# Second expert stage: tokens gathered by a slot map from one-hot matmuls, output sums gathered and scattered per expert

## Chip, cores and metric

The kernel runs on one core of one Trainium2 chip. The metric is the device time of one execution in microseconds (us). TensorE (PE) multiplies matrices, VectorE (DVE) and ScalarE (ACT) work elementwise, GpSimd (POOL) works elementwise and issues the DMAs whose rows are picked by an index, SyncE (SP) issues all other DMAs.

## What is computed

Two layers, each a cross attention and a mixture of experts, on x of 8 x 256 tokens with 256 channels; all matrices are float32. The change lies in the second expert layer, which works on all 2048 tokens at once:

```
logits = x @ wr;  probs = softmax(logits)             # x: 2048 normed token rows
top1, top2 = the two best of 8 experts per token
loc1 = place of the token among those that chose top1 first
loc2 = the same for second choices, counted after all first ones
keep a choice only where loc < C = 512                # 8 experts x 512 slots
t1, t2 = the two probabilities, scaled to sum 1
buf[expert, loc] = x                                  # rows put into slots
h = relu(buf @ w1 + b1);  y = (h @ w2 + b2) * 0.8     # 256 -> 1024 -> 256 channels
moe = t1 * y[top1, loc1] + t2 * y[top2, loc2]
out = x + moe                                         # x here: the residual
```

## The kernel before

Everything before the second expert stage is left alone by the change, but for two stores: first attention layer, first expert layer (`expert_rounds` with layer 0), then `attention_rounds_12` for the second and third attention. The third attention runs in turns, one batch of 256 tokens per step; in each turn SP loads stacked query and key parts for a later turn (L515), and, with a last small load (L491), the negated row maxima on which PE's next scores wait (`shifted`). DVE leaves the normed router rows in `XNall` (L907), POOL the residual in `Xall` (L668).

The second expert stage has these steps.

- **Routing** (DVE, L1258 to L1329): softmax over 16 x 8 logits, the two best experts, and with two matmuls (L1618, L1619) running counts, so that each token gets its place in its expert (`LOC`, L1299). For each of the two choices a chain of small operations makes `IDX`, the slot's row number (L1314).
- **Scatter** (POOL, L696): 32 indirect DMAs, each with 128 token rows of 257 floats (the last one is the token's number), into the DRAM buffer `expert_inputs`. It had been filled with zeros during the first expert stage (L562).
- **Slots in** (SP, L594 and L600): when all 32 scatters have landed (`s_scat`), the 512 slots of experts 0 and 1 are loaded into `ZS`, later those of expert e + 2.
- **Experts** (PE): `turn_inputs` transposes the 512 rows (L1575) and ACT writes them scaled to `ZT` (L824); `hidden` (L1589) multiplies by W1 through four PSUM banks, which ACT empties (L816, it needs the bias `B1S`); `outputs` (L1600) multiplies by W2, one tile of 128 slots at a time into one of four banks. PE's order is: hidden of expert e + 1, then outputs 0 to 3 of e, with the transposes of e + 2 ahead of output 3.
- **Outputs out**: DVE adds the bias `B2B` (L1246), POOL scatters each tile of 128 rows to the DRAM buffer `outputs_by_token` by destinations that DVE makes from the slot's token number (L1221 to L1226, L707). That buffer too had been zeroed (L566).
- **Sum** (L605 to L614, L1334 to L1342): when all is scattered, SP loads the buffer back in 8 DMAs (L609), DVE adds both choices with their gates to `Xall` (L1338, 32 operations), SP stores the result in four parts (L613).

W1, W2 and the biases of expert e + 2 are loaded by SP as soon as PE, and for the biases DVE, is through with those of e (`load_expert`, L587, L588).

Of the kernel before, what the change touches and what calls it, by code (L numbers as in the profile page):

```python
# [4 lines left out]
F32 = mybir.dt.float32  # L5
# [7 lines left out]
P = 128  # L13
# [23 lines left out]
DST_STEPS = 4  # L37
HEAD_STEPS = 2 * (2 + 3)
FIRST_STEPS = PICK_STEPS + 4 + 4 + 6
ROUTE_STEPS = FIRST_STEPS + 1 + 6  # L40
# [133 lines left out]
def bass_two_layer_cross_attention_moe(  # L174
# [6 lines left out]
    zbuf = nc.dram_tensor("expert_inputs", [NE * SLOT, C + 1], F32, kind="Internal").ap()  # L181
    decay_rows = nc.dram_tensor("decay_rows", [KDEC, 2, T], BF16, kind="Internal").ap()
    parked = nc.dram_tensor("query_key_parts", [2 * NPART, P, CT * T], BF16, kind="Internal").ap()
    gbuf = nc.dram_tensor("outputs_by_token", [2 * NB * T, C], F32, kind="Internal").ap()

    with ExitStack() as ctx:
# [8 lines left out]
        XNall = sb("XNall", [P, NT, C + 1])  # L195
# [60 lines left out]
        ZS = [carve(YALL, 1536 * r, ST, C + 1) for r in range(2)]  # L256
        ZT = [carve(YALL, 3072 + 1024 * r, CT, SLOT) for r in range(2)]
        YS = [carve(YALL, 5120 + 1024 * r, ST, C) for r in range(2)]
# [11 lines left out]
        GOT = [carve(XINT, 4096 * w, NT, C) for w in range(2)]  # L270
# [48 lines left out]
        ZERO = sb("ZERO", [P, C + 1])  # L319
# [4 lines left out]
        IDXF = sb("IDXF", [P, 2, NT])  # L324
        IDX = sb("IDX", [P, 2, NT], U32)
        FIRSTS = sb("FIRSTS", [P, NE])
        DST = sb("DST", [P, 2, ST])
        DSTI = [sb(f"DSTI{r}", [P, ST], U32) for r in range(2)]
# [25 lines left out]
        g_copy = sem("router_input_kept")  # L354
# [44 lines left out]
        s_zs = [sem(f"slot_rows_in{r}") for r in range(2)]  # L399
# [6 lines left out]
        s_zero = sem("expert_inputs_cleared")  # L406
# [3 lines left out]
        s_scat = sem("tokens_scattered")  # L410
        s_gzero = sem("outputs_by_token_cleared")
        v_dst = sem("destination_step")
        s_ysc = [sem(f"expert_output_scattered{r}") for r in range(2)]
        s_got = [sem(f"outputs_loaded{g}") for g in range(4)]
        v_out = sem("output_rows_ready")
        s_out = sem("output_stored")
# [29 lines left out]
        def _(sp):  # L446
# [33 lines left out]
            def body(t, lp, la, ls, lc, lo):  # L480
# [37 lines left out]
                else:  # L518
                    next_slot_rows()

# [41 lines left out]
            sp.dma_start(zbuf.rearrange("(p k) c -> p k c", p=P), ZERO[:, :].unsqueeze(1).to_broadcast([P, NE * SLOT // P, C + 1])).then_inc(s_zero, 16)  # L562
# [3 lines left out]
            sp.dma_start(gbuf.rearrange("(p k) c -> p k c", p=P), ZERO[:, 0:C].unsqueeze(1).to_broadcast([P, 2 * NT, C])).then_inc(s_gzero, 16)  # L566
# [14 lines left out]
            half = NE // 2  # L581

            def load_expert_1(m, par):
                e = 2 * m + par - NE
                load_expert(e, m, par, 1)
                held(v_y, ST * (2 * m + par - 1))
                sp.dma_start(B1S[par], b1[e]).then_inc(s_b12[par], 16)  # L587
                sp.dma_start(B2B[par], b2[e].partition_broadcast(P)).then_inc(s_b12[par], 16)  # L588

            def load_slots(m, par):  # L590
                e = 2 * m + par - NE
                held(p_h, use0(1, 2 * m + par - 1 - 1) + CT)
                held(v_dst, DST_STEPS * (2 * m + par - 1 - NE))
                sp.dma_start(ZS[par], zbuf.rearrange("(e a p) c -> e p a c", e=NE, p=P)[e]).then_inc(s_zs[par], 16)  # L594

            load_expert_1(half, 0)
            load_expert_1(half, 1)
            held(s_scat, 16 * 2 * NT)
            for par in range(2):
                sp.dma_start(ZS[par], zbuf.rearrange("(e a p) c -> e p a c", e=NE, p=P)[par]).then_inc(s_zs[par], 16)  # L600
            with sp.Fori(half + 1, 2 * half) as m:
                for par in range(2):
                    load_slots(m, par)
                    load_expert_1(m, par)
# [1104 lines left out]
```

## Time and profile before

| | |
|---|---|
| median of 3 runs | 1379.25 us (1378.94 to 1380.98) |
| the profiled execution | 1382.15 us, its span 1380.0 us |
| PE busy | 1132.5 us, 82% |
| DVE busy | 624.2 us, 45% |
| ACT, POOL busy | 410.7 us, 271.2 us |
| mean granted TensorE clock | 0.93 |
| chain that ended last | PE 64%, DVE 16%, issue 8%, DMA 5%, ACT 3%, POOL 3% |

The span goes from the first to the last instruction. The chain that ended last is followed back from the last instruction, at each step to what released it; its shares say which engine the time of the whole span is made of, and its pieces in order of time say the same of one stretch. "Issue" is time in which an engine waited for nothing that the profile shows.

### The profile page before, as it was taken

The page shows a single profiled execution, that of the slowest core. Times are in us where ns is not written, and L with a number is a line of the kernel's source. Part 1 is how long each engine was busy: PE and PEld are TensorE (multiplying, and loading weights), DVE is VectorE, ACT ScalarE, POOL GpSimd, SP SyncE. Part 2 cuts the span into 40 slices and gives each one's busy share as a digit, 9 for nine tenths or more (in the row PEclk, how much of TensorE's full clock was granted, in tenths as well). Part 3 has the DMA queues.
Part 4 walks back from the last instruction along what each step waited for, and adds up shares of the span by engine and source line. Part 5 has one row for each costly group of instructions (what it writes and reads, how often), then busy time and mean ns, then how long its engine had stood idle before and what let it go on. Part 6 is the DMA issues. An engine that isn't in the chain of part 4 may idle for free.

```text
span 1380.0 us, 18608 instructions
## 1 busy us (share of the span) xinstructions
PE 1132.5 (82%) x6488; PEld 744.8 (54%) x6488; DVE 624.2 (45%) x2243; ACT 410.7 (30%) x557; POOL 271.2 (20%) x215
## 2 busy tenths in 40 slices
PE   3798998669999998689899888888875059999992
PEld 2355655424676667556666665455543026667771
DVE  4578777460111012366666667876785100001014
ACT  2243453213111210234333444444532012221210
POOL 5333341000000000311221222223301621111111
PEclk9799999879999999789999999999996569999996
DMA  6744322190112253645542223432222412323415
GB/s 180 159 114 114 98 70 71 46 241 31 61 61 94 89 170 59 156 118 127 128 118 79 70 70 91 105 84 70 72 70 65 152 48 81 110 96 99 140 45 198
DMA packets 99289, 139.78 MB, mean 101 GB/s; under 512 B 15980, under 2 KB 81526, under 8 KB 99204
## 3 DMA queue, kind: packets, MB, share of 16 engines
q1 hardware_dynamic: 96132, 131.46, 34.5%
q0 software_dynamic: 3072, 7.22, 1.5%
q8 instruction: 49, 0.80, 0.3%
q14 instruction: 36, 0.29, 0.1%
HBM read 101.33 MB, written 37.92 MB: 101 GB/s over the span
## 4 chain that ended last, share of the span: by engine, by line
PE 64%; DVE 16%; issue 8%; DMA 5%; ACT 3%; POOL 3%; SPq 1%; DVEq 0%; POOLq 0%; ACTq 0%
PE PTT L1589 16%; PE PS L1600 8%; PE PS L1365 6%; PE PO L1424 5%; DVE JUNK L1067 4%; PE PM L1600 4%; PE PO L1600 4%; PE PTT L1409 4%; PE PM L1444 3%; PE PS L1388 3%; DVE MX L1062 3%; PE PTT L1559 2%; POOL expert_inputs L696 2%; PE PTT L1407 2%; ACT XINT L760 2%
## 5 line engine op out<-in xcount | busy, mean ns | idle before, releaser
L760 ACT ACTIVATE XINT<-PTT 128x1024 f32<-128x1024 f32 x160 | 160.9, 1024 | 114.1 <-PE PTT L1409 65.4
L1388 PE MATMUL PS<-STK 96*128 96x256 bf16 x768 | 142.8, 286 | 57.3 <-DVE MX L1067 26.9
L624 POOL TENSOR_TENSOR RSTD<-VE,POWH 128x2 f32<-128x2 f32 x48 | 34.3, 715 | 639.5 <-DVE VE L902 639.1
L1409 PE MATMUL PTT<-STK 99*128 99x256 bf16 (+1 forms) x768 | 137.3, 276 | 15.2 <-ACT XINT L760 11.6
L1388 PEld LDWEIGHTS PS<-STK 96*128 96x128 bf16 x768 | 56.8, 99 | 140.7 <-DVE MX L1067 57.1
L1067 DVE CUSTOM_DVE_ANT_0 JUNK<-PS,XINT 128x256 bf16<-128x256 f32 x256 | 95.4, 418 | 55.0 <-PE PS L1388 54.6
L1589 PE MATMUL PTT<-YALL,WREG 128*128 128x512 f32 x256 | 114.3, 603 | 2.4 <-issue 2.2
L1600 PE MATMUL PS<-WREG,STK 128*128 128x256 f32 x512 | 113.1, 379 | 0.0
L1589 PE MATMUL PTT<-XINT,WREG 128*128 128x512 f32 (+1 forms) x256 | 111.1, 592 | 0.8 <-issue 0.8
L1067 DVE CUSTOM_DVE_ANT_0 JUNK<-PS,YALL 128x256 bf16<-128x256 f32 x256 | 94.1, 418 | 31.4 <-issue 23.1
L1600 PEld LDWEIGHTS PS<-WREG,STK 128*128 128x128 f32 x512 | 97.3, 190 | 19.1 <-issue 6.7
L1365 PE MATMUL PS<-WREG,WQKV 128*128 128x256 f32 x384 | 93.0, 397 | 12.2 <-ACT WREG L738 9.7
L1409 PEld LDWEIGHTS PTT<-STK 99*128 99x128 bf16 (+1 forms) x768 | 73.2, 99 | 50.2 <-ACT XINT L760 20.0
L1062 DVE TENSOR_REDUCE MX<-PS 128x2 f32<-128x512 f32 x128 | 83.2, 671 | 34.3 <-PE PS L1388 34.1
L1424 PE MATMUL PO<-XINT,VA 128*32 128x256 f32 x1280 | 88.6, 396 | 0.7 <-DVE WREG L947 0.7
L1365 PEld LDWEIGHTS PS<-WREG,WQKV 128*128 128x128 f32 x384 | 74.8, 200 | 25.1 <-issue 12.5
L1221 DVE TENSOR_SCALAR DST<-cfs,FIRSTS 128x4 f32<-128x4 f32 x8 | 1.8, 229 | 188.8 <-PE PS L1600 188.8
L814 ACT ACTIVATE STK<-PTT 128x512 f32<-128x512 f32 x64 | 38.2, 597 | 156.0 <-PE PTT L1589 156.0
L1589 PEld LDWEIGHTS PTT<-YALL,WREG 128*128 128x128 f32 x256 | 48.8, 193 | 63.4 <-issue 57.0
L1238 DVE COPY YALL<-PS 64x256 f32<-64x256 f32 (+1 forms) x32 | 13.5, 422 | 151.7 <-PE PS L1600 151.5
L1589 PEld LDWEIGHTS PTT<-XINT,WREG 128*128 128x128 f32 x256 | 48.6, 190 | 59.8 <-issue 59.5
L671 POOL TENSOR_TENSOR WREG<-WREG,QKP 128x1024 f32<-128x1024 f32 x24 | 52.3, 2177 | 130.6 <-ACT QKP L722 112.0
(166 smaller groups left out, 1650.9 us busy)
## 6 DMA issues: line engine op xcount, KB each, us to landing
WREG<-in_w SPq DMA_DIRECT2D x32, 1024.0 KB, 5.9
query_key_parts<-QKP SPq DMA_DIRECT2D x24, 768.0 KB, 3.7
STK<-query_key_parts SPq DMA_DIRECT2D x96, 192.0 KB, 3.8
STK<-query_key_parts SPq DMA_DIRECT2D x96, 128.0 KB, 3.7
STK<-query_key_parts SPq DMA_DIRECT2D x96, 64.0 KB, 3.9
expert_inputs<-ZERO SPq DMA_DIRECT2D x1, 4112.0 KB, 22.3
YALL<-expert_inputs SPq DMA_DIRECT2D x8, 514.0 KB, 3.8
WREG<-in_ctxT SPq DMA_DIRECT2D x16, 256.0 KB, 3.4
```

The costliest lines, as they stand in the source:

```text
L671: nc.gpsimd.tensor_tensor(QKFLAT, QKFLAT, QKP[0], ALU.subtract).then_inc(g_split, 1)
L760: nc.scalar.activation(PT[lc][pr % 4].rearrange("p h a t -> p (h a t)"), PTT[pr % 2][:, :, :].rearrange("p h k -> p (h k)"), ACT.Exp).then ...
L814: ins = nc.scalar.activation(ht[:, par, f, :], src, ACT.Gelu)
L1062: ins = nc.vector.tensor_reduce(MX[:, a, 2 * hp:2 * hp + 2], bank, AX.X, ALU.max)
L1067: ins = nc.vector.tensor_tensor_reduce(out=JUNK[:, a, h], in0=bank[:, h, :], in1=BMK[t.next().par][:, 0, a, :] if ls == 0 else DECAY[:, a, :],
L1365: ins = mm(bk[:, mt * T:(mt + 1) * T], WQKV[r][:, w, a, mt * P:(mt + 1) * P], src[:, a, :], start=(a == 0), stop=(a == CT - 1))
L1388: ins = mm(bk[:, h * T:(h + 1) * T], QS[q.par][0:KSTK, 2 * hp + h, a * P:(a + 1) * P], KS[q.par][0:KSTK, 2 * hp + h, :], start=True, stop= ...
L1409: ins = mm(bk[:, a, :], KS[t.par][0:rows, 2 * pr + h, a * P:(a + 1) * P], QS[t.par][0:rows, 2 * pr + h, :], start=(lc == 2 or (lc == 1 and ...
L1424: ins = mm(PO[32 * g:32 * g + 32, 0:T], VA[t.par][:, a, 4 * j + g, :], PT[lc][(2 * j + g // 2) % 4][:, g % 2, a, :], start=(a == 0), stop= ...
L1444: ins = mm(PM[:, a * C:(a + 1) * C], OT[:, i, a * P:(a + 1) * P], WO[lo % 2][:, i, :], start=(i == 0), stop=(i == PAIRS - 1))
L1589: ins = mm(PTT[j // 2][:, j % 2, :], W1[par][:, c, f * P:(f + 1) * P], rhs, start=(c == 0), stop=(c == CT - 1))
L1600: ins = mm(bk[:, 0:C], ht[:, par, f, st * P:(st + 1) * P], W2[par][:, f, :], start=(f == 0), stop=(f == FT - 1))
```

## The change

- A **slot map** takes the place of the scatter into `expert_inputs`. Each choice's slot is split into a place in a tile of 128 (`LOWN`) and a number of the tile, 0 to 31 (`HIGHN`). DVE makes one-hot matrices of both (`OHL`, `OHH`), PE sums over all 32 groups of 128 choices the product of the one with the other weighted by the token's number (L1649), so that PSUM holds for each of 4096 slots the number of its token. DVE turns it into row numbers to read (`ROWI`, empty slots read row 0) and to write (`DSTI`, empty slots out of bounds).
- The normed rows (`normed_rows`) and the residual (`out`) are stored to DRAM, one batch per turn of the third attention (L536, L538).
- POOL **gathers** the rows of each expert from `normed_rows`, 128 at a time, straight into `ZS`, with a semaphore for each tile.
- The **gates by slot** (`GSLOT`) come from a second run of the same matmuls (L1655), after the first expert's hidden.
- The **running sums**: for each expert POOL gathers the rows of `out` that its tokens have (`GR`), DVE adds the expert's output times the gate (L1251), POOL scatters the sums back to `out`. The gathers of expert e wait until all scatters of e - 1 have landed (`s_ysc`).
- On SP and POOL at the program's start: the zero row and the token numbers in `XNall` go, four small constants on POOL (`LOWS`, `HIGH128`, `TILE128`) come.
- Both zero fills, the loads of `expert_inputs` and `outputs_by_token`, the final sum and the final stores are gone. The second stage's loops are written out instead of `Fori`.

Of the diff first the rows of SP, then of POOL, DVE (outputs, then routing) and PE:

```diff
+                if lo == 2:
+                    b = t.next(-1).batch(2)
+                    held(v_xr, NB + b + 1)
+                    sp.dma_start(rows2.rearrange("(i p) c -> p i c", p=P)[:, bass.ts(b, TT), :], XNall[:, bass.ts(b, TT), :]).then_inc(s_rows2, 16)
+                    held(g_base, b + 1)
+                    sp.dma_start(total.rearrange("(i p) c -> p i c", p=P)[:, bass.ts(b, TT), :], Xall[:, bass.ts(b, TT), :]).then_inc(s_base, 16)
...
-            held(s_scat, 16 * 2 * NT)
...
-                held(v_out, g + 1)
-                sp.dma_start(out.rearrange("b (a p) c -> p (b a) c", p=P)[:, 4 * g:4 * g + 4, :], Xall[:, 4 * g:4 * g + 4, :]).then_inc(s_out, 16)
-            held(s_out, 64)
+            held(s_base, 16 * NB)
+            held(s_ysc, 16 * ST * NE)
...
+            def gather_inputs(e):
+                par = e % 2
+                if e >= 2:
+                    pool.wait_ge(p_h, use0(1, NE + e - 2) + CT)
+                for st in range(ST):
+                    j = ST * e + st
                     nc.gpsimd.indirect_dma_start(
+                        out=ZS[par][:, st, :], out_offset=None,
+                        in_=rows2, in_offset=bass.IndirectOffsetOnAxis(ap=ROWI[:, j:j + 1], axis=0),
+                        bounds_check=NT * P - 1, oob_is_err=False).then_inc(s_zs[par][st], 16)
+            def gather_totals(e):
+                par = e % 2
+                wait(pool, s_ysc, 16 * ST * e)
+                for st in range(ST):
+                    j = ST * e + st
+                    nc.gpsimd.indirect_dma_start(
+                        out=GR[par][:, st, :], out_offset=None,
+                        in_=total, in_offset=bass.IndirectOffsetOnAxis(ap=ROWI[:, j:j + 1], axis=0),
+                        bounds_check=NT * P - 1, oob_is_err=False).then_inc(s_acc[par], 16)
+            def scatter_totals(e):
+                par = e % 2
+                for st in range(ST):
+                    j = ST * e + st
+                    pool.wait_ge(v_ys, j + 1)
+                    nc.gpsimd.indirect_dma_start(
+                        out=total, out_offset=bass.IndirectOffsetOnAxis(ap=DSTI[:, j:j + 1], axis=0),
+                        in_=GR[par][:, st, :], in_offset=None,
+                        bounds_check=NT * P - 1, oob_is_err=False).then_inc(s_ysc, 16)
+            pool.wait_ge(s_rows2, 16 * NB)
+            pool.wait_ge(v_map, 1)
+            gather_inputs(0)
+            gather_inputs(1)
+            pool.wait_ge(s_base, 16 * NB)
+            pool.wait_ge(v_map, 2)
+            for e in range(NE):
+                gather_totals(e)
+                if e + 2 < NE:
+                    gather_inputs(e + 2)
+                scatter_totals(e)
...
+            def expert_out_1(e):
+                par = e % 2
+                dve.wait_ge(s_b12[par], 32 * (e // 2 + 1))
+                for st in range(ST):
+                    j = ST * e + st
+                    bk = (PS[0], PS[1], PO, PM)[st]
+                    dve.wait_ge(p_y, ST * NE + j + 1)
+                    nc.vector.tensor_tensor(YS[:, st, :], bk[:, 0:C], B2B[par], ALU.add).then_inc(v_y, 1)
+                    dve.wait_ge(v_y, ST * NE + j + 1)
+                    if st == 0:
+                        dve.wait_ge(s_acc[par], 16 * ST * (e // 2 + 1))
+                    nc.vector.scalar_tensor_tensor(GR[par][:, st, :], YS[:, st, :], GSLOT[:, j:j + 1], GR[par][:, st, :],
+                                                   ALU.mult, ALU.add).then_inc(v_ys, 1)
...
+            s.step(nc.vector.tensor_tensor(LOC[:, 1], LOC[:, 1], SCN[:, 0, :, NT - 1].unsqueeze(1).to_broadcast([P, NT, NE]), ALU.add))
+            s.settle()
+            picked(LS[:, :, :], PICK, LOC)
+            s.step(nc.vector.tensor_scalar(QUART[:, :, :], LS[:, :, :], float(P), None, ALU.is_gt))
+            s.settle()
+            for i in range(2, ST):
+                s.step(nc.vector.scalar_tensor_tensor(QUART[:, :, :], LS[:, :, :], float(P * i), QUART[:, :, :], ALU.is_gt, ALU.add))
+                s.settle()
+            flat = lambda v: v.rearrange("p k i -> p (k i)")
+            s.step(nc.vector.scalar_tensor_tensor(LOWN[:, :], flat(QUART[:, :, :]), -float(P), flat(LS[:, :, :]), ALU.mult, ALU.add))
+            s.step(nc.vector.scalar_tensor_tensor(HIGHN[:, :], flat(QUART[:, :, :]), float(P), flat(ES[:, :, :]), ALU.mult, ALU.add))
+            s.settle()
+            by_high = lambda v: v.unsqueeze(2).to_broadcast([P, TILES, HIGHS])
+            nc.vector.tensor_tensor(OHH, HIGH128[:, :].unsqueeze(1).to_broadcast([P, TILES, HIGHS]), by_high(HIGHN[:, :]),
+                                    ALU.is_equal).then_inc(v_high, 1)
+            dve.wait_ge(v_high, 1)
             for k in range(2):
+                part = slice(NT * k, NT * k + NT)
+                nc.vector.tensor_tensor(HID[:, part, 1, :], OHH[:, part, :], TILE128[:, :].unsqueeze(2).to_broadcast([P, NT, HIGHS]),
+                                        ALU.mult).then_inc(v_high, 1)
+            for i in range(4):
+                part = slice(TILES // 4 * i, TILES // 4 * (i + 1))
+                nc.vector.tensor_tensor(OHL[:, part, :], LOWS[:, :].unsqueeze(1).to_broadcast([P, TILES // 4, P]),
+                                        LOWN[:, part].unsqueeze(2).to_broadcast([P, TILES // 4, P]), ALU.is_equal).then_inc(v_low, 1)
+            dve.wait_ge(p_map, 1)
+            s.step(nc.vector.tensor_reduce(IDS[:, :], PO[:, 0:2 * HIGHS].rearrange("p (w x) -> p x w", w=2), AX.X, ALU.add))
+            s.settle()
+            nc.vector.tensor_scalar(ROWI[:, :], IDS[:, :], -1.0, 0.0, ALU.add, ALU.max).then_inc(v_map, 1)
...
+            pe.wait_ge(v_high, 3)
+            pe.wait_ge(a_high, 1)
+            for j in range(TILES):
+                if j % (TILES // 4) == 0:
+                    pe.wait_ge(v_low, j // (TILES // 4) + 1)
+                ins = mm(PO[:, 0:2 * HIGHS], OHL[:, j, :], HID[:, j].rearrange("p w x -> p (w x)"), start=(j == 0), stop=(j == TILES - 1))
+            ins.then_inc(p_map, 1)
+            turn_inputs(NE // 2, 0)
+            hidden(NE // 2, 0, 1)
+            pe.wait_ge(v_gp, NPART)
+            for j in range(TILES):
+                ins = mm(PM[:, 0:NPART * HIGHS], OHL[:, j, :], HGT[:, j].rearrange("p w x -> p (w x)"), start=(j == 0), stop=(j == TILES - 1))
+            ins.then_inc(p_gate, 1)
+            turn_inputs(NE // 2, 1)
```

(TILES is 32, HIGHS 32, ST 4, C 256, NPART 3; `use0` counts PSUM banks that PE has filled.)

How the order of instructions moves is shown at three places; the line numbers of the changed kernel are its own. On DVE, from the places `LOC` on (L1299 before, L1305 now), first before:

```order
L1299 TENSOR_TENSOR XINT<-PS,XINT 128x256
L1284 TENSOR_TENSOR XINT<-XINT 128x128
L1286 TENSOR_REDUCE LS<-XINT 128x16
L1307 TENSOR_SCALAR FIT<-LS 128x16
L1310 SCALAR_TENSOR_TENSOR IDXF<-FIT,ES 128x16
L1312 TENSOR_TENSOR IDXF<-IDXF,LS 128x16
L1314 TENSOR_SCALAR IDX<-IDXF 128x16
```

On DVE now, right behind the same row; in the rows L1321 to L1330 XINT stands for the one-hot matrices, which lie in that region:

```order
L1308 TENSOR_TENSOR XINT<-XINT 128x128
L1290 TENSOR_TENSOR XINT<-XINT 128x256
L1292 TENSOR_REDUCE LS<-XINT 128x32
L1311 TENSOR_SCALAR QUART<-LS 128x32
L1314 SCALAR_TENSOR_TENSOR QUART<-LS,QUART 128x32 x2
L1317 SCALAR_TENSOR_TENSOR LOWN<-QUART,LS 128x32
L1318 SCALAR_TENSOR_TENSOR HIGHN<-QUART,ES 128x32
L1321 TENSOR_TENSOR XINT<-HIGH,HIGHN 128x1024
L1326 TENSOR_TENSOR XINT<-XINT,TILE 128x16x32 x2
L1330 TENSOR_TENSOR XINT<-LOWS,LOWN 128x1024 x4
L1334 TENSOR_REDUCE IDS<-PO 128x32
L1336 TENSOR_SCALAR ROWI<-IDS 128x32
```

Before, POOL's first DMA waited for the row `IDX`, six small operations behind `LOC`; now it waits for `ROWI`, which has seven operations of 512 or 1024 elements ahead of it.

On PE, from the counting matmuls to the second expert's hidden, now (before, the rows L1649 and L1655 were not there and the others stood in the same order):

```order
L1641 MATMUL PS<-XINT,cfs 128x256
L1642 MATMUL PS<-XINT,ONES 128x256
L1649 MATMUL PO<-XINT 128x64 x32
L1602 MATMUL PTT<-cfs,YALL 128x128 x8
L1616 MATMUL PTT<-YALL,WREG 128x512 x16
L1655 MATMUL PM<-XINT 128x96 x32
L1602 MATMUL PTT<-cfs,YALL 128x128 x8
L1616 MATMUL PTT<-YALL,WREG 128x512 x16
```

The map's 32 matmuls stand ahead of the first transposes, the gates' 32 between two pieces of work that PE did back to back.

On POOL, the indirect DMAs of the second expert stage now, up to the second expert's scatters; before there were 32 scatters (L696) and then one group of four (L707) per expert:

```order
L690 DMA YALL<-normed_rows,ROWI 128x256 x8
L701 DMA YALL<-out,ROWI 128x256 x4
L690 DMA YALL<-normed_rows,ROWI 128x256 x4
L712 DMA out<-YALL,DSTI 2048x256 x4
L701 DMA YALL<-out,ROWI 128x256 x4
L690 DMA YALL<-normed_rows,ROWI 128x256 x4
L712 DMA out<-YALL,DSTI 2048x256 x4
```

Each expert now has twelve indirect DMAs on POOL's queue where it had four, and eight stand ahead of the stage where 32 stood.

## Rows read from the trace of the kernel before

**Rows 1.** Windows: stretch, length, each engine's busy us (instructions), PEclk, DMA share, GB/s

```profile
287.80:540.30 252.50, 250.44 (x832) 158.78 (x832) 42.31 (x88) 47.88 (x79) 0.00 (x0) 0.99 0.30 88
1060.00:1119.00 59.00, 2.64 (x7) 1.67 (x7) 12.61 (x44) 0.31 (x1) 31.38 (x32) 0.50 0.45 149
1154.00:1353.60 199.60, 199.32 (x753) 138.09 (x751) 17.54 (x64) 40.37 (x61) 30.11 (x31) 1.00 0.30 101
1353.60:1380.00 26.40, 0.00 (x0) 0.00 (x0) 13.61 (x33) 0.00 (x0) 0.97 (x1) 0.59 0.73 243
```

**Rows 2.** Chain that ended last, second expert stage: start us, length us, what

```profile
1113.20 2.17 DMA expert_inputs<-XNall,IDX
...
1115.43 3.75 DMA YALL<-expert_inputs
...
1119.23 1.97 PE PTT L1575 x8
...
1122.11 15.90 PE PTT L1589 x32
...
1140.17 13.97 PE PTT L1589 x32
...
1336.28 3.45 PE PM L1600 x16
...
1350.10 3.47 PE PM L1600 x16
...
1354.83 2.42 DMA outputs_by_token<-YALL,DSTI
```

**Rows 3.** Timeline of the routing: start us, length us, operation, idle time before it

```profile
1070.23 0.58 DVE L1299 TENSOR_TENSOR XINT<-PS,XINT 128x256 f32<-128x256 f32 x1
...
1072.12 0.17 DVE L1314 TENSOR_SCALAR IDX<-IDXF 128x16 uint32<-128x16 f32 x1
...
1073.34 1.23 POOL L696 DMA_INDIRECT expert_inputs<-XNall,IDX  x1 [17.37 <-DVE LS L1286]
```

**Rows 4.** Groups by line: operation, count, busy us, mean ns of one, idle before

```profile
L1284 DVE TENSOR_TENSOR XINT<-XINT,cfs 128x256 f32<-128x256 f32 x1 | 0.4, 426 | 0.0
L1196 DVE TENSOR_TENSOR YALL<-cfs,POST 128x512 f32<-128x512 f32 x16 | 10.2, 684 | 0.0
L1407 PEld LDWEIGHTS PTT<-YALL,cbs 128*128 128x128 bf16 x128 | 12.4, 97 | 13.1 <-ACT XINT L760 6.9 <-DMA STK<-NMT 4.2 <-issue 0.4
L1338 DVE SCALAR_TENSOR_TENSOR Xall<-XINT,G,Xall 128x256 f32<-128x256 f32 x32 | 13.2, 480 | 9.5 <-DMA XINT<-outputs_by_token 9.3
L1246 DVE TENSOR_TENSOR YALL<-PS,YALL 128x256 f32<-128x256 f32 x16 | 6.7, 422 | 17.5 <-PE PS L1600 17.5
```

**Rows 5.** DMA issues: count, KB each, median us from issue to landing

```profile
WREG<-in_w SPq DMA_DIRECT2D x32, 1024.0 KB, 5.9
query_key_parts<-QKP SPq DMA_DIRECT2D x24, 768.0 KB, 3.7
...
YALL<-in_b SPq DMA_DIRECT2D x8, 128.0 KB, 4.6
...
expert_inputs<-XNall,IDX POOLq DMA_INDIRECT x32, 2.6
outputs_by_token<-YALL,DSTI POOLq DMA_INDIRECT x32, 3.6
```

**Rows 6.** Timeline, third attention: row maxima's load and the scores behind it

```profile
1010.91 0.73 SPq L491 DMA_DIRECT2D STK<-NMT  x1
...
1013.70 1.05 PE L1409 MATMUL PTT<-STK 99*128 99x256 bf16 x8 [1.49 <-DMA STK<-NMT]
```

**Rows 7.** Timeline, first experts: bias load's wait, and PE behind it

```profile
1175.19 2.42 ACT L816 ACTIVATE STK<-PTT,YALL 128x512 f32<-128x512 f32 x4 [8.76 <-DMA YALL<-in_b]
...
1175.93 7.13 PE L1589 MATMUL PTT<-YALL,WREG 128*128 128x512 f32 x16 [0.23 <-ACT STK L816]
```

**Rows 8.** Timeline, the program's start: PE's first work

```profile
13.93 1.09 PE L1457 MATMUL PS<-cfs,WREG 128*128 128x128 f32 x4 [13.93 <-DMA BO<-in_bo]
```

More of the change, by code:

```diff
@@ L323, in bass_two_layer_cross_attention_moe @@
         G12 = sb("G12", [P, 2, NT])
[L324 to L328, printed above, removed]
+        QUART = sb("QUART", [P, 2, NT])
+        LOWN = sb("LOWN", [P, TILES])
+        HIGHN = sb("HIGHN", [P, TILES])
+        GPART = sb("GPART", [P, NPART, TILES], BF16)
+        IDS = sb("IDS", [P, HIGHS])
+        EMPTY = sb("EMPTY", [P, HIGHS])
+        ROWI = sb("ROWI", [P, HIGHS], U32)
+        DSTI = sb("DSTI", [P, HIGHS], U32)
+        GSLOT = sb("GSLOT", [P, HIGHS])
+        LOWS = sb("LOWS", [P, P])
+        HIGH128 = sb("HIGH128", [P, HIGHS])
+        TILE128 = sb("TILE128", [P, NT])
         POST = sb("POST", [P, TT, NB * NE])
@@ L839, in _ @@
             nc.scalar.activation(PRR, PRR, ACT.Exp).then_inc(a_rt, 1)
-            def first():
-                turned(NE // 2, 0)
-                hidden(NE // 2, 0, 1)
-                turned(NE // 2, 1)
-            expert_rounds(act, first, step(1), 1)
+            act.wait_ge(v_high, 1)
+            nc.scalar.activation(HID[:, :, 0, :], OHH, ACT.Identity, scale=cst("token")[:, 0:1]).then_inc(a_high, 1)
+            turned(NE // 2, 0)
+            hidden(NE // 2, 0, 1)
+            turned(NE // 2, 1)
+            for e in range(NE + 1, 2 * NE):
+                hidden(e // 2, e % 2, 1)
+                if e + 1 < 2 * NE:
+                    turned((e + 1) // 2, (e + 1) % 2)
         @block.vector
         def _(dve):
-            nc.vector.memset(ZERO[:, :], 0.0)
             c = Steps(dve, v_const, 0)
@@ new lines, in expert_out_0 @@
+            def expert_out_0(m, par, last):
+                e = 2 * m + par
+                if last:
+                    combine_weights(Turn(NB // 2, 0, 1))
+                for st in range(ST):
+                    bk = (PS[0], PS[1], PO, PM)[st]
+                    dve.wait_ge(p_y, ST * e + st + 1)
+                    for h in range(2):
+                        ins = nc.vector.tensor_copy(yall[64 * par:64 * par + 64, (2 * st + h) * (NE // 2) + m, :],
+                                                    bk[64 * h:64 * h + 64, 0:C])
+                    ins.then_inc(v_y, 1)
@@ L1601, in outputs, with step @@
                 ins.then_inc(p_y, 1)
-            def step(layer):
-                def go(m, par, last):
-                    q = Turn(m, par)
-                    if not last:
-                        hidden(q.next().m, q.next().par, layer)
-                    for st in range(ST):
-                        outputs(m, par, layer, st)
-                        if st == 2 and layer == 1 and not last and not (isinstance(m, int) and m > NE // 2 and par == 0):
-                            turn_inputs(q.next(2).m, q.next(2).par)
-                return go
-            expert_rounds(pe, lambda: hidden(0, 0, 0), step(0), 0)
+            def step(m, par, last):
+                q = Turn(m, par)
+                if not last:
+                    hidden(q.next().m, q.next().par, 0)
+                for st in range(ST):
+                    outputs(m, par, 0, st)
+            expert_rounds(pe, lambda: hidden(0, 0, 0), step, 0)
             attention_rounds_12(pe, body)
```

228 lines of the change are left out of this document (80 added, 148 removed).

## The prediction, made before the changed kernel ran

> **What bounds the kernel now.** I read the windows first, then the chain that ended last, then the timeline at the two places where the windows show PE idle. In the second expert stage PE is busy 199.32 of 199.60 us at full granted clock [rows 1]; these are seven experts, 28.5 us each, and nothing that runs beside PE there is worth anything. Ahead of it lies a stretch of 59 us in which PE works 2.6 us, and behind it one of 26.4 us in which it does not work at all [rows 1]. So the change can earn in those two stretches alone, and it must not make PE wait between them.
>
> In the first stretch the index row is made at 1072.29 (1072.12 + 0.17) and POOL starts the first of 32 scatters at 1073.34 [rows 3], 1.05 later. The last starts at 1113.20 [rows 2]: 39.86 us for 31 steps, 1.286 us each. It lands after 2.17 us, then the load of the slots takes 3.75, and the first hidden starts at 1122.11 [rows 2], 2.93 us after the slots came. In the last stretch PE ends at 1353.57, the last scatter starts at 1354.83 and lands after 2.42 [rows 2]; then come loads, 32 DVE sums and stores up to 1380.0.
>
> **The first tokens.** DVE's row of places ends at 1070.81 [rows 3]. Behind it the change has one operation of 128 and two of 256 elements (0.43 each with 0.03 of settling, from the 426 ns row [rows 4]: 1.3 together), five of 32 elements (0.17 for such a row [rows 3] and 0.03: 1.0), then seven large ones. From 256 elements at 426 ns to 512 at 684 [rows 4] the price rises 0.258 per 256, so 1024 cost 1.20: one for the tiles' one-hot 1.2, two of 512 at 0.68 1.4, four for the places 4.8. That makes 9.7, to 1080.5. PE follows a quarter behind; only its last eight matmuls count, at most a weight load of 97 ns each [rows 4], 0.9 with the wake-up, and two small DVE operations 0.5: row numbers at 1081.9. ACT makes its half of the weighted matrix while DVE makes its own. POOL starts after 1.05, as before, at 1082.9; the first indirect DMA costs 1.53 (1.23 [rows 3] and the gap of 0.30), the others 1.286, so the fourth starts at 1087.0. No gather stands in this trace; the nearest row is the scatter of 128 rows, 2.6 from issue to landing [rows 5]. I take 2.6, between 2.17 of the last scatter and 3.75 of the whole slot load [rows 2]. The fourth tile is in at 1089.6. The 2.93 from slots to hidden shrinks to 2.2, as three of eight transposes (1.97 for eight [rows 2]) are done by then. **Hidden starts at 1091.8 instead of 1122.1: 30.3 saved**; 28 if the large operations cost 1.37 each and the tile lands after 3.75, 31 if all goes at the short ends. The slower clock of PE's first work stays: it idles before in both cases, and its first hidden took 15.90 where the next took 13.97 [rows 2].
>
> **The expert stage.** The gates' 32 matmuls lie on PE's path, between hidden and transposes. Such a row does not exist; a 128x128 weight load takes 97 ns [rows 4], so 32 cost 3.1 if nothing overlaps and half if half of each load hides under the matmul ahead. I take the middle, **2.3 lost**, ends 1.6 and 3.1.
>
> Twelve indirect DMAs per expert on POOL, 12 x 1.286 = 15.4, with a landing of 3.6 [rows 5] and a start of 0.8 make 19.9, which lies under 28.5. Counted from the end T of an expert's last output: bias add and sum take 0.95 (422 and 480 ns [rows 4]), POOL starts 0.83 later (1353.57 and the bias add's 0.43 against 1354.83 [rows 2]), the scatter lands 2.4 later, POOL starts again 0.83 later, four totals take 3.86 to the last issue and 2.4 to land: T + 11.3. DVE needs them when PE has done hidden (13.97) and one output (3.45): T + 17.4. The eighth gather lands at about T + 16.7; its tile is transposed behind the third output, T + 24.3. Both hide, with 6 and 7.6 us to spare; if that cover went, each expert would pay the excess. DVE's added sum (four at 0.48) and the four destination steps that go lie beside PE and cost nothing. On SP the slot loads go; weights and biases keep their order. The biases have no slack: ACT waited for one, and PE 0.23 behind it [rows 7]. If the new traffic delays the load from 4.6 to the 5.9 of a weight load [rows 5], six experts lose 1.3 each, 7.8; I take none, as the totals start at T + 5.05 and the bias is nearly in.
>
> **The third attention.** SP now issues two 256 KB stores per turn. In most turns PE projects ahead of the scores, and the row maxima's load has time. In the first turn without a projection PE waits for that load, issued at 1010.91, until 1013.70, 1.49 of it idle [rows 6], and the turn before has just issued the stores. 512 KB at the pace of the 768 KB store (3.7 [rows 5]) are 2.5 us, some of which is over by then. **1.0 lost**, ends 0 and 2.5. The Trainium skill (DMA: Bandwidth & Descriptors, Queues, rings and completion order) says that a DMA engine consumes the descriptors of one ring in order; by that rule the small load would wait out the stores that stand ahead of it, and the sum would have 2.5 here in place of 1.0.
>
> **The end.** PE's last expert but one ends at T = 1339.73 (1336.28 + 3.45 [rows 2]); from there to the end are 40.3. Now: totals landed at T + 11.3, first sum 0.48, POOL start 0.83, fourth scatter 3.86 later at T + 16.5, landed 2.42 later, SP's end 0.4: T + 19.3. PE's last output (T + 13.84) is done and summed before the fourth scatter can start. **21.0 saved**; 17.3 if the three landings take 3.6 [rows 5] in place of 2.4.
>
> **What costs nothing.** The zero fills lie in a stretch in which PE is busy 250.4 of 252.5 us [rows 1], so taking them away gives nothing. POOL's four constants at the start are covered by the load that PE waits for until 13.93 [rows 8]. Written-out loops give nothing where PE never idles.
>
> **Sum.** 30.3 + 21.0 - 2.3 - 1.0 = 48.0. The profiled execution took 1382.15, so 1334.2 for one like it; the median of the runs lies 2.9 lower, so **1331 us**.
>
> **Rivals.**
>
> - *The biases come late*: the 0.23 of rows 7 speaks for it, the start of the totals at T + 5.05 against. 7.8 more: 1339.
> - *A gather costs POOL twice a scatter*, 2.6 per issue, because each row is read from DRAM through an index; no row shows a gather, all 32 scatters agree on 1.286. Four more steps of 1.3 at the start and four at the end: 10.4 more, 1341; inside, 8 x 2.6 + 4 x 1.3 + 4.4 = 30.4 per expert would exceed 28.5 a little, 7 x 1.9 = 13 more at the worst, 1354.
> - *The round trip of the sums becomes the bound, and the kernel slower than before.* If small indirect DMAs went one after the other, each with its whole landing of 3.6, twelve and a start are 44.0 per expert against 28.5: seven times 15.5 is 108 more, the start 8 more, about 1447. It gets slower than before from 35.4 per expert, 2.9 per DMA, on (48 over seven periods). Against it: the 32 scatters stood 1.286 apart with landings of 2.6, so they overlapped. The Trainium skill (same page, Bandwidth) advises to batch DMAs to 1 MiB or more, since small ones move far below the peak rate; that speaks against replacing loads of 514 KB by gathers of 128 KB, and it would be this rival if nothing of a small DMA's time overlapped with the next one's.
> - *The first gather does not start when the map is ready*, because it waits for the last normed rows' store. That store can be issued when the router's input is made, before the routing starts; I see nothing for it.
>
> **Chances.** Forecast 0.70; late biases 0.12; dear gathers 0.13; serial round trip 0.03, of which 0.02 slower than before; the rest, unforeseen, 0.02, half of it slower. About 0.2% is what a measurement of this kernel can tell from no change, 2.8 us. So faster 0.96, same 0.01, slower 0.03. The range: the good ends (31, 21, -1.6, 0) give 1329, the bad ones (28, 17.3, -3.1, -2.5) 1340; it goes 3 further down, for steps of the map priced too dear, and takes in the late biases and the first of the dear gathers: 1326 to 1341.
>
> **What would show it.** Right: the first indirect DMA starts near 1083 and the fourth 4.1 later; hidden starts near 1092; PE busy over 99% from there to its last output; the gates' matmuls take 1.6 to 3.1; totals land before each expert's first output; about 5.5 us from PE's last matmul to the end. Wrong: gaps in PE between experts with a DMA named, a spacing of POOL's indirect DMAs above 1.3, the third attention's turns longer than before, or map operations well over 1.2 each.

## The result, and the profile after

| | before | changed |
|---|---|---|
| median of 4 runs each | 1380.12 us (1378.94 to 1382.25) | 1344.74 us (1343.62 to 1345.61) |
| profiled execution: span | 1380.0 us | 1343.5 us |
| ratio of the times | | 0.9742, 95% interval 0.9725 to 0.9758 |

The change takes 36.5 us off the span, where 48.0 had been forecast; 1344.74 lies above the range, which ended at 1341. Single executions of one kernel differ by some us before the second expert stage is even reached: the exponential that opens the routing starts at 1061.48 before, at 1062.19 after, and between 1058.85 and 1065.74 in the ten runs below. So stages are compared inside their traces, and medians beside that.

The windows of the changed kernel: stretch, its length, busy us of PE, weight loads, DVE, ACT and POOL, then the granted clock, the DMA share and GB/s. The cuts are: routing and first gathers, first expert, the next six periods, the last outputs, the end.

```profile
1062.91:1094.23 31.32, 7.18 (x44) 4.49 (x45) 22.63 (x53) 2.70 (x3) 9.26 (x7) 0.50 0.50 166
1094.23:1127.47 33.24, 32.09 (x105) 15.22 (x106) 0.26 (x1) 11.75 (x17) 8.99 (x9) 0.94 0.23 71
1127.47:1303.76 176.29, 172.28 (x626) 114.07 (x625) 21.91 (x48) 39.68 (x60) 68.41 (x68) 1.00 0.39 119
1303.76:1331.40 27.64, 27.62 (x128) 23.96 (x127) 6.19 (x14) 0.69 (x1) 9.01 (x9) 1.00 0.10 31
1331.40:1343.50 12.10, 0.00 (x0) 0.00 (x0) 0.91 (x2) 0.00 (x0) 3.05 (x4) 0.60 0.12 43
```

Three things differ from what the prediction wanted to see. PE is busy 172.28 of 176.29 us in the middle, 97.7% and not over 99%. Hidden starts at 1094.23, not near 1092. And the last window, in which PE does nothing, is 12.1 us long, not 5.5; before it was 26.4 [rows 1].

**The first gathers.** Timeline of the changed kernel: start us, length us, operation, idle time before it with its releaser.

```profile
1083.08 1.27 POOL L690 DMA_INDIRECT YALL<-normed_rows,ROWI  x1 [26.32 <-DVE DSTI L1339]
...
1084.58 3.50 DVE L1363 TENSOR_TENSOR XINT<-XINT,GPART 128x1024 bf16<-128x1024 bf16 x3
1084.65 2.04 POOL L690 DMA_INDIRECT YALL<-normed_rows,ROWI  x1 [0.31 <-issue]
...
1087.00 1.95 POOL L690 DMA_INDIRECT YALL<-normed_rows,ROWI  x1 [0.30 <-issue]
...
1089.26 0.99 POOL L690 DMA_INDIRECT YALL<-normed_rows,ROWI  x1 [0.30 <-issue]
```

The first gather starts at 1083.08, 0.2 from the forecast although the routing began 0.7 later, so the map was priced right to half a us. But the second and third take 2 us each while DVE makes the three gate matrices, and the fourth, on which the first expert waits, starts 6.2 us after the first and not 4.1: 2.1 late, and 2.3 behind the forecast of 1087.0.

**Between two experts.** Timeline of one change of experts; PE's hidden of the next expert began at 1142.16.

```profile
1142.40 0.38 SPq L574 DMA_DIRECT2D WREG<-in_w  x1
...
1142.87 0.53 SPq L602 DMA_DIRECT2D YALL<-in_b  x1
...
1143.45 0.42 SPq L603 DMA_DIRECT2D YALL<-in_b  x1
...
1143.96 0.39 SPq L571 DMA_DIRECT2D WREG<-in_w  x1
...
1149.35 2.42 ACT L833 ACTIVATE STK<-PTT,YALL 128x512 f32<-128x512 f32 x4 [9.44 <-DMA YALL<-in_b]
...
1150.09 3.27 PE L1616 MATMUL PTT<-YALL,WREG 128*128 128x512 f32 x7 [0.90 <-ACT STK L833]
...
1151.97 1.05 POOL L701 DMA_INDIRECT YALL<-out,ROWI  x1 [6.89 <-DMA out<-YALL,DSTI]
```

This is the picture of rows 7, with PE's wait grown from 0.23 to 0.90: ACT gets the biases later. It waits for both bias loads with one semaphore (`s_b12`), and the second, the output bias, ends that wait. This is its piece of the chain that ended last: start us, length us.

```profile
1143.45 5.83 DMA YALL<-in_b
```

It came in at 1149.28, and ACT starts at 1149.35; the hidden layer's own bias, which is all that ACT reads there, took 5.3 from 1142.87 and was in 1.1 us earlier. The waits of this kind are 4.0 us in all. What is new stands on SP: 0.5 us behind the biases goes the 1 MB load of the next expert's W1. In the kernel before it was issued 17.8 us behind them (1188.32 against 1170.51), because the slot load (L594), with its wait for DVE's destinations, stood between. POOL's gathers of the totals wait too, 6.89 us, for the scatter that was issued at 1144.10; the longest landing of a scatter is 7.2, the median 2.5.

**The end.** The last pieces of the chain of the changed kernel, then the rows of the lines at which the two programs close, of the changed kernel and of the one before (duration in ns three times: shortest, median, longest; then the start).

```profile
1326.29 2.77 DMA YALL<-out,ROWI
...
1334.38 0.99 POOL out L712
```

```profile
L185 POOLq DRAIN  x1: 10340/10340/10340, 1332.9 to 1332.9; - x1
...
L185 SPq DRAIN  x1: 13/13/13, 1336.9 to 1336.9; - x1
```

```profile
L186 POOLq DRAIN  x1: 6372/6372/6372, 1354.7 to 1354.7; - x1
```

The totals land at 1329.06, 11.5 us after T = 1317.6 (DVE starts on the output of T at 1317.61), and the fourth scatter starts at T + 16.8: forecast T + 11.3 and T + 16.5. SP has seen the last landing by 1336.9. Then only one instruction is open: POOL's closing drain, which ends at 1343.3, 8.9 us after the last scatter's issue began. It stands in the trace of before as well, 6.37 us long, but there it ended at 1361.1, 19 us before the program did.

### The profile page after: what moved, and what is told of

The parts are those of the page before. It is cut to its first block, busy times and chain, and to the rows that moved or that the text cites. A ratio compares the mean times of both kernels' runs of the same rounds, so it can differ in the third digit from the quotient of the medians.

```text
span 1343.5 us, 18445 instructions
## 1 busy us (share of the span) xinstructions
PE 1142.5 (85%) x6530; PEld 751.7 (56%) x6552; DVE 633.6 (47%) x2224; ACT 412.3 (31%) x558; POOL 308.8 (23%) x250
## 4 chain that ended last, share of the span: by engine, by line
PE 66%; DVE 16%; issue 7%; ACT 4%; DMA 4%; POOL 1%; SPq 1%; POOLq 0%; DVEq 0%; ACTq 0%
PE PTT L1616 16%; PE PS L1627 8%; PE PS L1391 6%; PE PO L1450 6%; DVE JUNK L1083 4%; PE PTT L1435 4%; PE PM L1627 4%; PE PO L1627 4%; PE PM L1470 3%; PE PS L1414 3%; DVE MX L1078 3%; PE PTT L1585 2%; PE PS L1399 2%; ACT XINT L777 2%; PE PM L1564 2%
## 5 line engine op out<-in xcount | busy, mean ns | idle before, releaser
L777 ACT ACTIVATE XINT<-PTT 128x1024 f32<-128x1024 f32 x160 | 161.1, 1024 | 113.6 <-PE PTT L1435 64.7
L1435 PE MATMUL PTT<-STK 99*128 99x256 bf16 (+1 forms) x768 | 138.4, 278 | 16.5 <-ACT XINT L777 11.2
L1247 DVE TENSOR_TENSOR YALL<-PS,YALL 128x256 f32<-128x256 f32 x16 | 6.8, 425 | 142.3 <-PE PS L1627 142.3
```

The lines of the kernel that those rows point to most:

```text
L777: nc.scalar.activation(PT[lc][pr % 4].rearrange("p h a t -> p (h a t)"), PTT[pr % 2][:, :, :].rearrange("p h k -> p (h k)"), ACT.Exp).then ...
L1435: ins = mm(bk[:, a, :], KS[t.par][0:rows, 2 * pr + h, a * P:(a + 1) * P], QS[t.par][0:rows, 2 * pr + h, :], start=(lc == 2 or (lc == 1 and ...
```

## Experiments

The theory: the missing 11.5 us are three losses that have nothing to do with each other, the gathers beside DVE's multiplications (some 2), the biases that come late (4 to 5), and POOL's drain (some 6). Each has a rival that the runs below were to tell apart.

**e1: W1 later.** In the load of W1 of the second stage:

```diff
                     held(p_h, use0(layer, 2 * m + par - 1))
+                    if layer == 1:
+                        held(v_y, ST * (2 * m + par - 2) + 1)
```

> SP issues the next expert's W1 only after the first output of the expert ahead has been read, some 17 us later, as in the kernel before. Theory (the biases stand behind W2 and beside W1's 1 MB, which the removed wait used to hold back): the bias load's median landing falls from 5.7 us to about 4.6, PE's waits for ACT's hidden rows fall from 4.0 us in all to under 1, the period of an expert falls from 29.4 to 28.6, and the whole is 4 to 5 us shorter than the changed kernel: about 1340.5. The scatters' longest landing falls from 7.2 to about 2.6, so the totals' gathers start near T + 5 instead of T + 9.6. Rival (the small indirect transfers themselves slow the bias load): landing stays at 5.7, time stays at 1344.7.

Measured: 1341.98 us (ratio to before 0.9727, 0.9709 to 0.9745). The expert stage in its window, first hidden to PE's last output, changed kernel and e1:

```profile
1094.23:1331.38 237.15, 231.99 (x856) 153.26 (x856) 28.36 (x63) 52.12 (x78) 86.39 (x86) 0.99 0.33 102
```

```profile
1090.94:1323.10 232.16, 230.94 (x856) 153.31 (x856) 28.27 (x63) 52.12 (x78) 86.16 (x86) 0.99 0.35 104
```

5.0 us shorter, and PE no longer waits for ACT's hidden rows at all. The biases landed in 4.9 and 5.0 (medians) instead of 5.7 and 5.3. Of the 5.0, 0.6 lie ahead of the second hidden (18.80 us against 19.43, at a granted clock of 0.92 against 0.89). From the second hidden to PE's last output, all at full granted clock, it is 213.36 us where the changed kernel takes 217.72 and the kernel before 213.38. Nothing but the place of W1's load differs, so its early issue is what made the biases late. The medians lie 2.8 us apart, less than the 4 to 5 that were expected, and the two intervals overlap (0.9725 to 0.9758 for the changed kernel), so it is the windows that show the gain. The rest of the expectation was too good: the longest scatter still took 6.4 instead of 7.2, and from SP's issue of W2 to the totals' first gather it is 7.2 us where it was 9.6.

**e2: the bias early.** The bias of hidden gets its own semaphore and is loaded between W1 and W2:

```diff
+                if layer == 1:
+                    if not first:
+                        held(a_h, use0(1, 2 * m + par - 1))
+                    sp.dma_start(B1S[par], b1[e]).then_inc(s_b1[par], 16)
                 if not first:
                     held(p_y, ST * (2 * m + par - 1))
...
-                sp.dma_start(B1S[par], b1[e - NE]).then_inc(s_b12[par], 16)
```

> The hidden layer's bias gets a semaphore of its own and is loaded behind W1, as soon as ACT has read the bias two experts back, some 28 us before it is needed; W1, W2 and the output bias stay as in the changed kernel. Theory (PE's waits between experts are ACT waiting for this one load): PE's waits in the expert stage fall from 4.0 us to under 0.5, the time is 4 to 5 us shorter than the changed kernel, about 1340, although the scatters still land late (7.2 at the longest) and the totals still start near T + 9.6. Rival (PE waits because ACT is slower or W1 comes late): the waits stay and are put down to another releaser, time 1344.7.

Measured: 1339.38 us (0.9696, 0.9677 to 0.9715). The stage:

```profile
1095.60:1327.97 232.37, 231.22 (x856) 154.31 (x856) 28.26 (x63) 54.09 (x78) 86.33 (x86) 0.99 0.33 104
```

4.8 us shorter, with W1 where the change had put it; from the second hidden on it is 212.14 us in place of 217.72. So PE was held by ACT's wait for the biases; W1's traffic delays them, and loading the hidden layer's in time makes that harmless. The edit does two things at once, though: it also frees ACT from the output bias. In the changed kernel that load landed 0.7 to 1.1 us behind the other in each of the six periods, about as much as PE waited (0.9 at most), so a semaphore of its own might have done most of it without moving a load; no run shows that. The output bias now lands in 6.8 us (median) and nobody waits for it.

**e3: the gates later.**

```diff
             s.settle()
+            dve.wait_ge(s_zs[0][ST - 1], 16)
             for i in range(NPART):
```

> DVE makes the three gate matrices only after the fourth gathered tile has landed. Theory (POOL's second and third gathers took 2.04 and 1.95 us because DVE's operations with two SBUF inputs ran then): gathers 2 to 4 take 1.0 each, the fourth starts near 1087.0 instead of 1089.26, the first hidden starts near 1092 instead of 1094.2, and the time is 2 us shorter than the changed kernel: about 1342.7. Rival (the first gathers are slow by themselves, their rows coming from DRAM for the first time): gathers 2 and 3 stay near 2.0, time 1344.7.

Measured: 1342.04 us (0.9726, 0.9708 to 0.9744). Timeline:

```profile
1082.01 1.27 POOL L690 DMA_INDIRECT YALL<-normed_rows,ROWI  x1 [25.95 <-DVE DSTI L1339]
...
1083.58 1.01 POOL L690 DMA_INDIRECT YALL<-normed_rows,ROWI  x1 [0.31 <-issue]
...
1086.19 1.00 POOL L690 DMA_INDIRECT YALL<-normed_rows,ROWI  x1 [0.30 <-issue]
...
1091.20 5.04 PE L1617 MATMUL PTT<-YALL,WREG 128*128 128x512 f32 x7 [0.92 <-issue]
1091.41 1.96 POOL L690 DMA_INDIRECT YALL<-normed_rows,ROWI  x1 [0.30 <-issue]
```

The first four gathers stand 1.57, 1.31 and 1.30 apart, and from the first gather to the first hidden it is 9.2 us in place of 11.2: 2.0 us, as expected. The medians are 2.7 apart, but the intervals overlap here too. The moved multiplications run from 1089.00 to 1092.50 now. Of the second expert's gathers the one that begins at 1091.41, inside the third of them, takes 1.96; the one at 1090.11, which begins 0.12 before the first of them ends, takes 1.00.

**e5: reductions in the same place**, as e3, with this ahead of the added wait:

```diff
+            for i in range(NPART):
+                s.step(nc.vector.tensor_reduce(SM[:, :], OHL[:, 8 * i:8 * i + 8, :].rearrange("p i (a b) -> p (i a) b", a=2), AX.X, ALU.add))
+                s.settle()
```

> As in the run with the gates made later, but in the place where the three multiplications stood DVE now does three added reductions of 1024 bf16 elements (one SBUF input each, results unused). Theory (POOL is held by DVE's two inputs from SBUF, not by DVE being busy): gathers 2 to 4 stay at 1.0 each. Rival (any large DVE operation on SBUF holds POOL): gathers that begin inside a reduction take about 2.0, as 2.04 and 1.95 in the changed kernel.

Timeline:

```profile
1083.59 3.73 DVE L1363 TENSOR_REDUCE SM<-XINT 128x16 f32<-128x1024 bf16 x3
1083.65 1.01 POOL L690 DMA_INDIRECT YALL<-normed_rows,ROWI  x1 [0.30 <-issue]
1084.97 1.00 POOL L690 DMA_INDIRECT YALL<-normed_rows,ROWI  x1 [0.31 <-issue]
1086.28 1.00 POOL L690 DMA_INDIRECT YALL<-normed_rows,ROWI  x1 [0.30 <-issue]
```

The run took 1342.94 us, the only one of this kernel. DVE is as busy as in the changed kernel, but reads one tensor, and POOL is not held. A reduction also writes less, but the traces have rows against that as the reason: in the changed kernel a gather that began 0.25 before the end of one of DVE's sums (L1251, 128x256, both tensors in SBUF) took 1.12, and in e3 one that began 0.28 before the end of a bias add of the same size (L1247, one operand in PSUM) took 1.00. It is the operation with two operands in SBUF that holds POOL. The Trainium skill (SBUF — State Buffer, Who interferes with whom) says that a VectorE instruction with two SBUF inputs contends with a GpSimd instruction that reads SBUF, and that the one issued first goes first; for the multiplications the traces agree: 2.04 for the gather that starts 0.07 after the first multiplication, 1.01 beside reductions, and 0.96 for the one of e10 (below) that starts in the same 0.01 us as the multiplication, which then took 1.26 in place of 1.23. That the gather reads its index column from SBUF is the likely link; no run shows it.

**e4, e10, e11: what the drain depends on.** e4 leaves out three of the last expert's four scatters (`if e == NE - 1 and st < ST - 1: continue`), e10 gathers 64 of 128 rows in the 32 input gathers (`ROWI[0:P // 2, j:j + 1]`), e11 leaves out 24 of those gathers (`gather_inputs(e + 2)` goes). So their results are not those of the layer; each ran once, in 1348.89, 1344.36 and 1340.59 us.

> The last expert scatters only its fourth tile; the scatters of its first three tiles are left out, so their sums are not written. It tells what POOL's closing drain depends on. In the changed kernel it ended 7.9 us after the last scatter was issued, behind four scatters 1.3 apart; in the kernel before 5.3 us after one that stood alone. Theory (POOL has background work per indirect DMA that lags behind its issue): the last scatter is issued at about 1333.2, the drain ends 5.3 us after its issue ends, the span is about 1339.7. Rival (a fixed time behind the last DMA, whatever came ahead of it): 7.9, span about 1342.3. Rival (the drain waits for the scatter's landing): it ends within 0.5 us of the landing, span about 1337.

> The 32 gathers of the experts' inputs bring only 64 of their 128 rows; the other half of the inputs is left out. 96 indirect DMAs, as in the changed kernel, with 16 x 128 rows fewer. Theory A (the drain costs per indirect DMA): it ends 8.9 after the last issue began. Theory B (it costs per row or descriptor): 1.3 less, 7.6.

> The gathers of the inputs of experts 3 to 8 are left out (those experts compute on the rows of the first two), which leaves 72 indirect DMAs. Theory (per indirect DMA, 1.04 + 0.082 each): the drain ends 6.9 us after the last issue began. Rival (the difference of 6.28 and 8.90 came from the kind of the last DMAs or from their spacing): 8.9.

The last scatter's issue began at 1338.17 in e4, 1333.43 in e10 and 1331.59 in e11. The drains' rows at the closing line, in the same order:

```profile
L185 POOLq DRAIN  x1: 8915/8915/8915, 1337.9 to 1337.9; - x1
```

```profile
L185 POOLq DRAIN  x1: 10358/10358/10358, 1332.0 to 1332.0; - x1
```

```profile
L185 POOLq DRAIN  x1: 8050/8050/8050, 1330.5 to 1330.5; - x1
```

A row's start and length give the end: 1346.9 in e4. In e4 the theory of that run fell: the last scatter stood alone, as before, and the drain still ended 8.7 us after its issue began, not 6.3. The landing does not end it either, as SP had seen it by 1340.7, and a fixed time of 8.9, the other rival, does not fit the 6.28 before. Set beside the number of indirect DMAs in the whole program, though, all agree: 64 and 6.28 before (a last issue at 1354.83), 93 and 8.69 in e4, 96 and 8.90 in the changed kernel. A line through the first and last, 1.04 + 0.082 each, gave 6.93 for e11's 72, which is what it took; e10, with 96 but fewer rows, took 8.90. So the drain's time goes with the number of indirect DMAs, not with their rows or their landing.

**e9: a drain of its own, where it costs nothing.**

```diff
                     gather_inputs(e + 2)
+                if e == NE - 2:
+                    nc.gpsimd.drain()
                 scatter_totals(e)
```

> POOL gets one more drain, behind the totals' gathers of the last expert but one, where it has nothing to issue for 8 us. So far the closing drain ended 6.28 us after the last indirect DMA's issue began with 64 indirect DMAs in the program, 8.69 with 93 and 8.90 with 96: 1.04 and 0.082 for each. Theory (the drain works off something left by every indirect DMA since the start or the last drain): the early drain takes about 8 us beside PE's work, the closing one has 12 left and ends about 2.0 us after the last issue, so that the landing of the last scatter (2.5) sets the end: 6.3 us shorter than the changed kernel, about 1338.4. Rival (it costs the whole count each time, or a fixed time): the closing drain still ends 8.9 after the last issue, time 1344.7 or later.

Measured: 1339.87 us (0.9706, 0.9690 to 0.9722). The early drain (it stands behind a gather whose issue began at 1300.59) and the closing one (behind a scatter of 1334.13), each by its line:

```profile
L728 POOLq DRAIN  x1: 10488/10488/10488, 1298.0 to 1298.0; - x1
```

```profile
L185 POOLq DRAIN  x1: 4412/4412/4412, 1332.7 to 1332.7; - x1
```

The median is 4.9 us below the changed kernel's, where 6.3 were expected. The early drain ends 7.93 us after the 84th indirect DMA's issue began, as the line says (1.04 + 84 x 0.082 = 7.93), under PE's work. The closing one ends 2.98 after the last issue, not 2.0. It ends 0.5 us after SP saw the last landing (1336.65), as in e12 and e13, so the landing may hold it; no run separates that. From PE's last output to the end it is 6.2 us now.

**e12 and e13: all together.** e12 is e2, e3 and e9 in one kernel. e13 adds a semaphore for each tile of the last expert's totals:

```diff
-                    if st == 0:
+                    if e == NE - 1:
+                        dve.wait_ge(s_last[st], 16)
+                    elif st == 0:
                         dve.wait_ge(s_acc[par], 16 * ST * (e // 2 + 1))
```

> The hidden bias early, the gate matrices later and the drain early, together. If the three losses are separate, they add: 4.8 (expert stage, 237.15 to 232.4 us from the first hidden to PE's last output), 2.0 (first gather to first hidden, 11.2 to 9.2) and 5.9 (PE's last output to the end, 12.1 to 6.2) make 12.7 less than the changed kernel: about 1332. If the drain's gain were only a shift of the same work, or the expert stage took up what the front gives, it would stay above 1337.

> The same, and in the last expert each tile's totals have a semaphore of their own, so that DVE adds tile by tile and does not wait for the fourth gather. Theory (the last four scatters stand 1.29 apart on POOL, the last issued 3.0 us after PE's last output because the first had to wait for all four totals): the first three go out earlier, the last is issued about 1.8 after PE's last output, 1.2 us less: about 1331. Rival (the closing drain or the landing takes it back): the same time as the run without it.

Measured: 1332.62 us (0.9646, 0.9624 to 0.9668) and 1330.37 us (0.9626, 0.9603 to 0.9648). The windows from the first hidden to PE's last output and from there to the end, e12 and e13:

```profile
1092.64:1324.30 231.66, 230.51 (x856) 153.73 (x856) 29.58 (x65) 54.12 (x78) 87.61 (x86) 0.99 0.34 105
1324.30:1330.38 6.08, 0.00 (x1) 0.00 (x0) 0.91 (x2) 0.00 (x0) 3.01 (x4) 0.89 0.24 86
```

```profile
1092.94:1324.47 231.53, 230.38 (x856) 153.75 (x856) 29.66 (x65) 54.11 (x78) 89.49 (x88) 0.99 0.34 106
1324.47:1329.39 4.92, 0.00 (x1) 0.00 (x0) 0.91 (x2) 0.00 (x0) 0.98 (x1) 0.97 0.15 53
```

The three gains add: 12.7 less than the changed kernel was expected, 12.1 measured between the medians. e13's end is 1.2 us shorter than e12's, as expected; the intervals of the two ratios overlap, so it is the windows that show it. Both beat the changed kernel and the one before.

## Why the prediction missed

Direction and most of the size were right: the two idle stretches of PE gave the gain, and the expert stage hid POOL's twelve indirect DMAs per expert. Term by term, in us of the span:

| term | forecast | measured | why |
|---|---|---|---|
| first tokens | 30.3 saved | 28.6 saved (from the routing's exponential to hidden, 60.6 against 32.0) | two gathers held by DVE, 2.0; the rest 0.3 better |
| gates' matmuls on PE | 2.3 lost | 1.4 lost (from the first hidden to the second, 18.06 against 19.43) | the 32 took 1.5, just under the low end of 1.6 |
| late biases | nothing | 4.3 lost (from the second hidden to PE's last output, 213.38 against 217.72) | W1 issued 17 us earlier |
| third attention | 1.0 lost | nothing | see below |
| end | 21.0 saved | 14.3 saved | POOL's drain; e9 gave 5.9 back |

- **The first gathers.** The price of 1.286 per issue holds (1.30 from start to start in the same queue) for all on which an expert waited but the two that ran into the multiplications (2.04, 1.95). The step that failed is "the others 1.286", taken from scatters during which DVE had little to do. The landing was right (2.68 against 2.6), and so was the map. "Dear gathers", the rival of twice the price, is refuted: gathers and totals' gathers cost 0.99 to 1.05 where POOL is left alone, but for the very first (1.27). So is the serial round trip: gathers that land after 2.8 stand 1.30 apart.
- **The expert stage.** The step that failed is "weights and biases keep their order". They do, but the slot load that the change takes off SP carried the wait that held W1 back, and its going let a 1 MB load start right behind the biases. The prediction saw that the bias had no slack [rows 7] and priced a late one at 7.8, as a rival, with the gathers as the cause; the loss was 4.3, and the cause a load that had been there all along. It read rows 7 as a wait for one load, where ACT waits for two. POOL's round trip hid, as forecast, but not with the 6 and 7.6 us to spare: the totals' gathers began at T + 9.6 to 9.8 in five of the six periods, not at T + 5.05, and the totals landed 1.1 to 2.6 us before DVE's sum, the eighth gather 2.6 to 3.8 us before its transpose. In e2 the smallest of these margins were 0.1 and 0.7. That this part of the forecast came out is in part luck.
- **Third attention.** The load of the row maxima was issued 2.4 us behind the second of the two stores:

```profile
1009.17 0.38 SPq L536 DMA_DIRECT2D normed_rows<-XNall  x1
1009.64 0.41 SPq L538 DMA_DIRECT2D out<-Xall  x1
...
1012.00 0.74 SPq L504 DMA_DIRECT2D STK<-NMT  x1
...
1014.74 1.05 PE L1435 MATMUL PTT<-STK 99*128 99x256 bf16 x8 [1.44 <-DMA STK<-NMT]
```

  From its issue to PE it takes 2.74, before 2.79 [rows 6], and PE waits 1.44 for it, before 1.49. The stores cost nothing, though they were still under way: they landed 4.0 and 4.2 us after their issues, at 1013.18 and 1013.81. What was left of them when the load was issued, 1.8 us, was less than the 2.79 that the load took before with no store ahead of it. The Trainium skill's rule of ring order (DMA: Bandwidth & Descriptors, Queues, rings and completion order), which would have made it 2.5 lost, is not refuted by this: PE got the load behind the stores, and no later than without them.
- **The end.** Every step up to the start of the last scatter held to 0.4 us. The failed step is "SP's end 0.4": the program ends when the last engine is through, and that is POOL, not SP. The drain's row was in the trace of before; 19 us of other work covered it. The change took that cover away, and with 96 indirect DMAs in place of 64 it made the drain 2.6 us longer.

Together 1.7 (first tokens), 3.4 (5.7 in the expert stage where 2.3 was forecast) and 6.7 (end) make 11.8; the routing began 0.7 later than before, within the spread of executions, where 1.0 was forecast, so 11.5 are missing: the whole gap between the forecast gain of 48.0 and the 36.5 measured. With the three losses undone (e12) the kernel takes 1332.62, against 1331 forecast; that it comes so near is in part luck, as the gates were priced 0.9 too dear and the third attention 1.0.

## What to carry to other kernels

When a transfer or a step is removed, look for the waits that it carried in its queue: what stood behind it now starts earlier, and collides with whatever is small and urgent there. Look, too, at what else a semaphore counts: ACT waited for a load that it does not read. When a kernel's tail is cut, look up when each engine's last instruction ended, closing drains included; what the old tail hid is the new tail. And put DVE's operations with two operands in SBUF where POOL has nothing to issue that anyone waits for.

## What was not expected of the hardware

- POOL's drain takes time for each indirect DMA since the last drain: 6.28, 6.93, 8.69 and 8.90 us after the last issue began for 64, 72, 93 and 96 of them, 7.93 for 84. A drain in the middle of the program works this off beside other engines' work. SP's closing drain took 13 ns, POOL's 10340.
- An indirect DMA that POOL begins inside a DVE multiplication of two SBUF operands ends 0.9 us after that multiplication does (0.89 and 0.87 in the changed kernel, 0.88 and 0.87 in e3), where 1.0 is its whole length alone. A gather that begins together with the operation is not held (0.96 in e10). Nor were two that began 0.01 and 0.10 into a sum of the changed kernel (L1251, 0.49 long; 1.00 each), where one that began 0.23 into it took 1.12; so which record starts first does not decide it alone. How much DVE's three multiplications were slowed by gathers no run shows, as gathers ran beside them in each; they took 3.50 us in the changed kernel and in e3.
